# Moving the issue of the transposing transfers from SyncE's queue to ScalarE's queue

**Trace summary.** One profiled execution on the slowest core, in us unless ns is written; L12 is line 12 of the kernel. 1 busy time (PEld: TensorE's weight loads), 2 busy tenths in 40 slices (PEclk: granted clock), 3 DMA queues, 4 the chain that ended last, 5 costly groups with the idle time before them and its releaser, 6 DMA issues.

```text
span 1454.0 us, 21802 instructions
## 1 busy us (share of the span) xinstructions
PE 1428.5 (98%) x7060; PEld 1183.9 (81%) x7060; DVE 912.0 (63%) x1658; ACT 785.8 (54%) x2017; POOL 481.5 (33%) x446
## 2 busy tenths in 40 slices
PE   8999999999999999999999999999999998999989
PEld 6788888888888888888888888888887876778766
DVE  6645634525546566667666766677668777777754
ACT  5554455444446566666666666666665332543321
POOL 3472344614342042333333333333334222122310
PEclk9999999999999999999999999999999999999999
DMA  7435444445653545445454445554422678436763
GB/s 251 169 123 202 168 145 174 159 149 189 222 183 124 202 146 174 140 144 174 138 174 140 154 136 167 163 179 160 129 90 97 195 231 223 153 114 205 232 174 101
DMA packets 135151, 239.60 MB, mean 165 GB/s; under 512 B 38784, under 2 KB 55168, under 8 KB 134528
## 3 DMA queue, kind: packets, MB, share of 16 engines
q1 hardware_dynamic: 133888, 232.95, 49.5%
q10 hardware_dynamic: 1152, 5.24, 0.9%
HBM read 157.42 MB, written 73.40 MB: 159 GB/s over the span
## 4 chain that ended last, share of the span: by engine, by line
PE 89%; DVE 4%; DMA 3%; issue 2%; ACT 1%; SPq 1%; POOL 0%; ACTq 0%; DVEq 0%
PE bank L74 25%; PE bank L76 25%; PE bank L75 25%; PE bank L884 8%; PE bank L896 4%; DMA ff_w_raw<-w 2%; DMA ff_chosenT<-ff_chosen 1%; DMA pr_xf<-ctxT 1%; PE bank L1359 1%; PE bank L1346 1%; DVE ff_hid L1276 1%; PE bank L1324 1%; DVE ff_xf L236 0%; DVE ff_used_s L1281 0%; PE bank L620 0%
## 5 line engine op out<-in xcount | busy, mean ns | idle before, releaser
L759 POOL TENSOR_TENSOR at_wo_s<-at_wo_raw,at_wo_s 128x512 fp32r<-128x512 f32 x128 | 165.4, 1293 | 426.8 <-ACT at_wo_s L804 426.8
L787 ACT ACTIVATE at_e<-bank,at_negmax 128x128 f32<-128x128 f32 x512 | 181.5, 367 | 168.4 <-DVE at_negmax L838 168.3
L74 PE MATMUL bank<-at_wo_s,at_o 128*128 128x512 f32 x512 | 221.7, 433 | 0.2 <-DVE at_o L830 0.2
L76 PE MATMUL bank<-at_wo_s,at_o 128*128 128x512 f32 x512 | 201.9, 394 | 0.0
L75 PE MATMUL bank<-at_wo_s,at_o 128*128 128x512 f32 x512 | 200.4, 391 | 0.0
L347 DVE SCALAR_TENSOR_TENSOR pr_qo<-bank,pr_qo 128x512 f32<-128x512 f32 x120 | 82.5, 688 | 176.7 <-PE bank L76 97.6
L268 ACT ACTIVATE pr_qo<-bank 128x512 f32<-128x512 f32 x160 | 95.6, 598 | 172.2 <-PE bank L76 171.1
L74 PE MATMUL bank<-pr_odd,pr_wop 128*128 128x512 f32 x400 | 158.5, 396 | 0.2 <-ACT pr_qo L268 0.2
L76 PE MATMUL bank<-pr_odd,pr_wop 128*128 128x512 f32 x400 | 156.0, 390 | 0.0
L75 PE MATMUL bank<-pr_odd,pr_wop 128*128 128x512 f32 x400 | 155.8, 390 | 0.0
L830 DVE TENSOR_TENSOR at_o<-bank,at_o 128x512 fp32r<-128x512 f32 x128 | 88.5, 691 | 88.1 <-ACT at_o L778 88.1
(11 more groups left out here) (146 smaller groups left out, 3266.3 us busy)
## 6 DMA issues: line engine op xcount, KB each, us to landing
q_d<-pr_qo SPq DMA_DIRECT2D x64, 512.0 KB, 2.6
at_q<-q_d SPq DMA_DIRECT2D x64, 512.0 KB, 3.6
at_wo_raw<-wo SPq DMA_DIRECT2D x128, 256.0 KB, 2.7
pr_wraw<-w_pairs SPq DMA_DIRECT2D x40, 512.0 KB, 3.5
h_d<-ff_ho SPq DMA_DIRECT2D x28, 512.0 KB, 2.9
ff_hid<-h_d SPq DMA_DIRECT2D x56, 256.0 KB, 3.4
v_d<-pr_vo SPq DMA_DIRECT2D x32, 256.0 KB, 2.0
k_d<-pr_qo SPq DMA_DIRECT2D x16, 512.0 KB, 3.4
```

The costliest lines, as they stand in the source:

```text
L74: nc.tensor.matmul(out, sh, mh, start=start, stop=False, skip_group_check=read_between)
L76: return nc.tensor.matmul(out, sl, mh, start=False, stop=stop, skip_group_check=read_between)
L759: self.nc.gpsimd.tensor_tensor(to[:, 1], self.wo_raw[:, number % 2], to[:, 0], ALU.subtract).then_inc(self.wo_low, 1)
L787: last = self.nc.scalar.activation(self.e[:, i], self.s_ps[:, i * KEYS:(i + 1) * KEYS], ACT.Exp, bias=self.negmax[:, i:i + 1], accum_out=s ...
```

**Starting point.**

| what | before |
|---|---|
| median of 3 runs | 1455.43 us |
| profiled execution | 1455.76 us, span 1454.0 us |
| TensorE busy (matmul) | 1428.5 us, 98% |
| VectorE busy | 912.0 us, 63% |
| ScalarE busy | 785.8 us, 54% |
| GpSimd busy | 481.5 us, 33% |
| mean granted TensorE clock | 0.997 |

**Computes.**

```python
def _L0_ffn_ref(x, c1_w, c2_w, w1, w2t):
    DIM, INTER, SPARSITY, RANK = 512, 1792, 32, 16
    xf = x.reshape(B * T, M)                       # 2048 tokens
    inter = xf @ c1_w.T @ c2_w.T                   # scores
    n_blocks = INTER // SPARSITY                   # 56
    blk = inter.reshape(B * T, n_blocks, SPARSITY)
    idx = jnp.argmax(blk, axis=-1) + jnp.arange(0, INTER, SPARSITY)
    w1_g = w1[idx]
    w2_g = w2t[idx]
    h = jax.nn.relu(jnp.einsum('bkm,bm->bk', w1_g, xf))
    return jnp.einsum('bk,bkm->bm', h, w2_g)
...
x = x + _L0_xattn_ref(_layernorm(x, axis=-1), ctx_4096, L0_xattn_Wq, L0_xattn_Wk, L0_xattn_Wv, L0_xattn_Wo)
x = x + _L0_ffn_ref(_layernorm(x, axis=-1), L0_ffn_c1_w, L0_ffn_c2_w, L0_ffn_w1, L0_ffn_w2t)
```

**Change tried.**

`transpose_chosen` keeps its waits and its transfer, but is called in ScalarE's program. In the jobs it stands behind the last copy of the job, and the jobs that carry one are 1, 2, 3 and 5 in place of 1, 3, 4 and 5; in the slots it stands at the end of slots 0, 2, 6 and 10, behind everything else that ScalarE does there.

```diff
--- before.py
+++ after.py
@@ -1098,16 +1098,6 @@
         sp.dma_start(self.hid[:, number % self.H_RING], self.h_d[T, i % (NI // 2), :, half]
                      ).then_inc(self.h_loaded[number % self.H_RING], 16)
 
-    def transpose_chosen(self, sp, chunk):
-
-        T, c = chunk // TC, chunk % TC
-        sp.wait_ge(self.chosen_done, FQ * (chunk + 1))
-        wait(sp, self.mask_done, NI * (T - 1))
-        if T == 1:
-            sp.wait_ge(self.shared.x1_stored, 16 * NT)
-        sp.dma_start(self.chosenT[T % 2][:, :, c * P:(c + 1) * P], self.chosen[:, chunk % 2], transpose=True
-                     ).then_inc(self.cT_loaded[chunk % 2], 16)
-
     def load_w2(self, sp, number):
 
         if number == 0:
@@ -1184,6 +1174,16 @@
         wait(act, self.score_done, self.SCORES * (T - 1))
         self.nc.scalar.activation(self.t_s[T % 2][:], self.piece_bank(T)[:], ACT.Copy).then_inc(self.t_copied, 1)
 
+    def transpose_chosen(self, act, chunk):
+
+        T, c = chunk // TC, chunk % TC
+        act.wait_ge(self.chosen_done, FQ * (chunk + 1))
+        wait(act, self.mask_done, NI * (T - 1))
+        if T == 1:
+            act.wait_ge(self.shared.x1_stored, 16 * NT)
+        act.dma_start(self.chosenT[T % 2][:, :, c * P:(c + 1) * P], self.chosen[:, chunk % 2], transpose=True
+                     ).then_inc(self.cT_loaded[chunk % 2], 16)
+
     def high_w2_row(self, act, number):
         p, i, raw = number // NI, number % NI, number % self.RAW_RING
         act.wait_ge(self.w2_loaded[raw], 16 * (number // self.RAW_RING + 1))
@@ -1436,7 +1436,7 @@
         LOAD_W_SLOT, HIGH_W_SLOT = NI + 4, NI + 11
 
 
-        CHUNK_JOB, CHUNK_SLOT = [1, 3, 4, 5], [0, 2, 6, 10]
+        CHUNK_JOB, CHUNK_SLOT = [1, 2, 3, 5], [0, 2, 6, 10]
 
         def pair_score(p, number):
             return 2 * p + number // ff.SCORES, number % ff.SCORES
@@ -1524,8 +1524,6 @@
                     if i > 0:
                         for tile in range(2):
                             ff.store_job(sp, job - 1, tile)
-                    if i in CHUNK_JOB:
-                        ff.transpose_chosen(sp, 2 * TC * p + CHUNK_JOB.index(i))
                     if i == 3:
                         for row in range(ff.RAW_RING):
                             ff.load_w2(sp, NI * p + row)
@@ -1548,8 +1546,6 @@
                     if p == 0 and slot == LOAD_W_SLOT:
                         for job in range(ff.FIRST_JOB[1], ff.FIRST_JOB[1] + 2):
                             ff.load_first_w(sp, job)
-                    if slot in CHUNK_SLOT:
-                        ff.transpose_chosen(sp, 2 * TC * p + TC + CHUNK_SLOT.index(slot))
                     if i in range(3, 3 + TC):
                         ff.load_res(sp, T, i - 3)
                     if p == 0 and slot in range(TC):
@@ -1725,6 +1721,8 @@
                     if job == last:
                         ff.high_used(act, 2 * NI * p)
                     ff.copy_u3(act, job)
+                    if ff.weights_of(job) in CHUNK_JOB:
+                        ff.transpose_chosen(act, 2 * TC * p + CHUNK_JOB.index(ff.weights_of(job)))
                 ff.high_used(act, 2 * NI * p + 1)
                 ff.copy_c21(act, last)
                 for slot in range(2 * NI):
@@ -1751,6 +1749,8 @@
                             ff.high_sums(act, 1, SPLIT_SLOT.index(slot))
                         if slot == HIGH_W_SLOT:
                             ff.high_next_w(act)
+                    if slot in CHUNK_SLOT:
+                        ff.transpose_chosen(act, 2 * TC * p + TC + CHUNK_SLOT.index(slot))
 
         @block.vector
         def _(dve):
```

**Forecast.** TensorE was taken to bound the kernel. Its 8.6 us of idle time plus about 1.5 us of clock in each of two stretches gave about 11.6 us; half, 5 to 6 us, was taken: 1450 us, range 1444.5 to 1456.

**Outcome.** The edit hardly moved the run time (-0.16%).

The kernel takes 1452.42 us after the change (median of 20 runs, 1449.76 to 1458.1), against 1455.43 us before (20 runs, 1452.59 to 1457.73). The ratio is 0.9984, with a 95% interval of 0.9977 to 0.9991: about 2.3 us faster by the ratio, 3.0 us by the medians, between 1.3 and 3.3 us.

What follows compares the result with a forecast made beforehand.

Steps and rivals of the forecast that it cites:

- TensorE waits in the first dozen slots of a half, and about 11.6 us could be had there: First dozen slots of each half: TensorE's waits and lowered clock, about 11.6 us in all, are the most better ordering can return.
- the 3 us of clock: Two 50 us stretches in the first dozen slots: a granted clock of 0.97 costs about 1.5 us in each.
- Nothing from the jobs: Feed-forward jobs: TensorE hardly waits there, so no effect either way was expected.
- The rows of w2 stand behind the transposes in SyncE's order: Slots: w2 loads queue behind transposes holding SyncE 2.69 and 2.26 us; taken out, rows leave about 2.5 us earlier.
- ScalarE holds still for each issue, 2 to 2.5 us, and can afford it: Slots: each issue stops ScalarE an estimated 2 to 2.5 us; four per half fit its 35 us of idle time.
- ScalarE issues 2 to 3 us earlier at slots 0, 2 and 6: Slots 0, 2 and 6: ScalarE finishes slots early, so it can issue transposes about 2 to 3 us before SyncE did.
- Not all of the lead survives as earlier landings, so half of the 11.6 us comes back: 1450 us: First dozen slots: DMA engines 0.85 and 0.74 busy eat some lead; 5 to 6 us gained over both halves.

**Why the prediction was right, and where its size was off.**

- *TensorE waits in the first dozen slots of a half, and about 11.6 us could be had there* (8.6 us of idle time and about 3 us of lower clock). The place was right: with the transposes of the slots alone on ScalarE the kernel took 1453.01 us, the full change 1452.42 us. Of the 3 us of clock the profile of the full change shows nothing returned: TensorE was granted 0.50 of its clock once in each half, behind a wait, before and after.
- *Nothing from the jobs.* Right: with only the jobs' transposes on ScalarE the time was 1455.36 us against 1455.61 us, ratio 1.0001.
- *The rows of w2 stand behind the transposes in SyncE's order.* Borne out by the trace: where ScalarE idled 4.26 and 5.30 us for rows 8 and 12 in the first half's slots, it idles 1.52 and 1.15 us for them after the change, and TensorE's late stalls of 0.98, 1.95 and 1.01 us are gone. Putting one row ahead of the transposes of slots 0, 2 and 6 on SyncE gave only 1.2 us; there ScalarE waited 5.29 us for the next row, and the transposes left later too. So how much of the gain comes from the rows and how much from transposes that leave earlier was not separated.
- *ScalarE holds still for each issue, 2 to 2.5 us, and can afford it.* The holding measured 1.39 to 2.70 us, median 1.85 us, and the trace puts no stall of TensorE down to it. It is affordable only while the queue moves: with the first transpose issued one slot later, the one behind it held ScalarE for 7.81 us, and the kernel took 1458.84 us.
- *ScalarE issues 2 to 3 us earlier at slots 0, 2 and 6.* Only at slot 0 was there a lead in both halves. Counted from the first mask of the half, the transposes of slots 0, 2 and 6 left 3.4 us earlier, 0.2 us later and 1.9 us earlier in the first half, and 3.4 us earlier, 0.9 us later and 1.0 us later in the second. At slot 2 the lead was lost because ScalarE itself waited 5.89 and 6.87 us for row 5 of w2. Slot 10 was left out of the forecast: its transpose, the last of a half, left 3.0 us earlier in the first half and landed 1.9 us earlier, but left 0.9 us later in the second and landed 2.4 us later.
- *Not all of the lead survives as earlier landings, so half of the 11.6 us comes back: 1450 us.* This term was mis-sized. The range (1444.5 to 1456) held the 1452.42 us, but the gain was 3.0 us by the medians, not 5 to 6. At slot 0 not some but more than all of the lead was lost: the transpose left 3.4 us earlier and landed 1.4 us later, because on a second queue it took 9.7 us where SyncE's took 4.8 us, and it slowed the loads beside it from about 4 to about 8 us. VectorE's wait for it grew from 1.82 to 3.39 us, and TensorE got two new stalls of 2.06 and 3.04 us. The forecast had no term for what an early transfer does to its neighbours, and they were the wait that ended last: row 5 of w2, issued 1.0 us behind the transpose, took 9.0 us, and VectorE still waited for ScalarE's work behind that row when the transpose had landed.

The main cause of the measured outcome is thus two effects that work against each other, both in the slots. Taking the transposes out of SyncE's order lets the late w2 rows come sooner, and in the first half the last transpose, which takes TensorE's late stalls of 3.9 us in all away; and the first transpose of the slots in each half, on a second queue beside SyncE's loads, gives back a large part of that, 5.1 us of new waits in the one profile of the full change and about half of the gain by the medians (3.0 us with it, 6 us without). The second is shown from both sides: issued at the same moment from SyncE's queue, that transpose landed in 4.9 us with the loads beside it at 4.4 to 5.2 us; and the full change with only that transfer given back to SyncE took 1448.87 us, 6 us less than before instead of 3. The Trainium skill's page "DMA: Bandwidth & Descriptors" says under "Queues, rings and completion order" that each DMA engine takes turns between the queues that have work, packet by packet. The profile of the full change agrees with that as far as it goes: 1824 packets of the transpose on the second queue ran beside 725 packets of SyncE's in 9.8 us, and both were late. That taking turns is the mechanism was not measured by itself.

What decides whether the collision strikes is left open. In the profiles of the full change, of the slots' transposes alone, and of the one with the first given back, it hit the first transpose of the slots in all four halves in which ScalarE issued it at slot 0 (9.0 to 10.5 us), and in two later transposes as well (12.0 and 12.9 us, both of slot 6 in a second half), while the other transposes that ScalarE issued at slots 2 and 6 in these three profiles landed in 4.3 to 6.7 us. A crowded queue at the issue is not enough: with six of SyncE's transfers under way, the transpose of slot 2 in the first half of the full change landed in 5.3 us. Counted 2 us after the issue, four to six of SyncE's transfers were under way in the six slow cases of these profiles and at most three in the others, but for one with four (6.7 us). No run tested this pattern.

**What to carry to other kernels.**

Before a transfer goes to another queue, look at what the DMA engines do at that moment: if they are near full (0.85 of the stretch here), an earlier issue on a second queue can mean a later landing, for it and for its neighbours, and the neighbours' delay can be the one that counts. Split such a change by transfer: the ones that something in the old order stands behind can be worth moving, and one that other work waits for in a crowded stretch may be better off in order on the old queue, moved up. Compare profiles from a common event near the change on, since a different start of the kernel can be as large as the effect.

**What was not expected of the hardware.**

- A DMA transpose issued by SyncE landed in 4.1 to 6.7 us wherever it stood, in all traces of this study; of the 62 issued by ScalarE, 52 landed in 4.0 to 6.7 us and ten, all in the slots, in 8.0 to 13.3 us. The loads beside the slow ones went from about 4 to 8 us and more.
- The issue itself can hold ScalarE far longer than the usual 1.3 to 3.1 us: 7.81 and 4.03 us, in the two halves of one run, when another transpose was still under way on its queue, issued 2.4 us before.
- At the start of the kernel the first matmuls are spaced 0.43 us apart, as they are where the granted clock is 0.50 later on, and then 0.23 us. That phase ended at about 12.5 us in the profile of before and at 9.8 us in that of after, which makes 1.2 us (six matmuls at 0.20 us) of the 2.3 us by which the two profiles differ ahead of the change.
